# Two graph layers on one core: the node work beside the select stages gets other places in the loop

**Profiler page.** How to read it: one execution, slowest core, us unless ns; L and a number is a source line. 1 busy time by engine, 2 the same in 40 slices (tenths; PEclk the granted TensorE clock), 3 DMA queues, 4 the chain that set the end, 5 groups by cost and what they waited for, 6 DMA issues and landing times. The chain is left out here.

```text
span 9800.8 us, 164617 instructions
## 1 busy us (share of the span) xinstructions
PE 6933.3 (71%) x43325; PEld 5090.6 (52%) x43326; DVE 6204.0 (63%) x13200; ACT 4969.3 (51%) x15752; POOL 4252.6 (43%) x4224
## 2 busy tenths in 40 slices
PE   3787824777777778974777367887887886777294
PEld 2677723555555556853666334444444442556294
DVE  1777765777667766742666767777777785775122
ACT  3444404666666663321555277887887882221031
POOL 0210045777777772002100067777777773331303
PEclk7888857988888888876999778898888896987597
DMA  3421125444444441003211133333333331000365
GB/s 92 111 62 48 51 32 120 112 112 112 113 112 113 112 110 52 27 22 80 60 60 60 52 108 98 95 98 99 95 97 98 95 101 53 11 11 4 112 212 168
DMA packets 490397, 827.82 MB, mean 84 GB/s; under 512 B 156320, under 2 KB 290175, under 8 KB 489000
## 3 DMA queue, kind: packets, MB, share of 16 engines
q0 software_dynamic: 184672, 495.03, 19.0%
q1 hardware_dynamic: 276680, 300.84, 10.6%
q10 hardware_dynamic: 28576, 27.53, 0.8%
HBM read 717.47 MB, written 107.25 MB: 84 GB/s over the span
## 5 line engine op out<-in xcount | busy, mean ns | idle before, releaser
L1881 POOL DMA_INDIRECT agg_got<-table,step_src x1664 | 1751.4, 1053 | 684.6 <-issue 468.6
L1144 POOL DMA_INDIRECT agg_got<-table,step_src x1664 | 1621.8, 975 | 523.5 <-issue 422.1
L1900 ACT ACTIVATE agg_wx<-agg_got,edge 128x65 f32<-128x65 f32 x6656 | 1638.2, 336 | 157.2 <-DMA agg_got<-table,step_src 143.9
L1162 ACT ACTIVATE agg_wx<-agg_got,edge 128x65 f32<-128x65 f32 x4992 | 1255.0, 336 | 782.2 <-DMA agg_got<-table,step_src 716.1
L1210 PE MATMUL pair<-agg_wx,agg_hot 128*128 128x260 f32 x3328 | 1049.9, 450 | 453.5 <-ACT agg_wx L1162 292.2
L2097 PE MATMUL pair<-agg_wx,agg_hot 128*128 128x260 f32 x3328 | 1047.2, 445 | 410.5 <-ACT agg_wx L1900 221.8
L2097 PEld LDWEIGHTS pair<-agg_wx,agg_hot 128*128 128x128 f32 x3328 | 656.7, 213 | 915.8 <-ACT agg_wx L1900 553.3
L549 PEld LDWEIGHTS pair<-select_tab,select_hot 128*128 128x128 bf16 x18816 | 982.6, 104 | 139.0 <-issue 114.5
L549 PE MATMUL pair<-select_tab,select_hot 128*128 128x100 bf16 x18816 | 1009.4, 218 | 61.1 <-DVE select_hot L621 58.5
L1210 PEld LDWEIGHTS pair<-agg_wx,agg_hot 128*128 128x128 f32 x3328 | 679.0, 220 | 676.4 <-ACT agg_wx L1162 455.9
L635 DVE TENSOR_TENSOR select_prod<-pair,select_mask 128x800 f32<-128x800 f32 x392 | 387.0, 987 | 502.9 <-PE pair L549 502.9
(11 more groups left out here) (537 smaller groups left out, 12288.6 us busy)
## 6 DMA issues: line engine op xcount, KB each, us to landing
select_low<-lo_row SPq DMA_DIRECT2D x392, 256.0 KB
exp_w<-in_e_w SPq DMA_DIRECT2D x105, 512.0 KB, 3.3
agg_got<-table,step_src POOLq DMA_INDIRECT x3328, 2.8
slot_x<-zeros ACTq DMA_DIRECT2D x1, 13440.0 KB, 68.3
exp_x<-slot_x SPq DMA_DIRECT2D x105, 128.0 KB
slot_y<-exp_y ACTq DMA_DIRECT2D x105, 128.0 KB, 2.5
table<-proj_t_tab SPq DMA_DIRECT2D x50, 130.0 KB, 1.9
agg<-start_rec SPq DMA_DIRECT2D x2, 3136.0 KB, 11.0
```

Of the source, the lines that this page charges most:

```text
L1144: pool.indirect_dma_start(rows(b["got"][:, step % U, :, :]), None, net.table, bass.IndirectOffsetOnAxis(ap=net.step_src[:, step:step + 1], ...
L1162: ins = act.activation(b["wx"][:, q % RING, i, h, :], b["got"][:, (2 * q + i) % U, h, :], ACT.Copy, scale=net.edge[:, bass.ds((it * PAIRS ...
L1881: pool.indirect_dma_start(rows(b["got"][:, step % U, :, :]), None, net.table, bass.IndirectOffsetOnAxis(ap=net.step_src[:, step:step + 1], ...
L1900: ins = act.activation(b["wx"][:, m % RING, i, h, :], b["got"][:, (2 * m + i) % U, h, :], ACT.Copy, scale=net.edge[:, bass.ds((j * SHARE * ...
```

**Timings so far.**

| | before |
|---|---|
| median of 3 runs | 9807.2 us (9791.36 to 9811.78) |
| profiled execution | 9802.57 us, span 9800.8 us |
| TensorE matmul, weight load | 71%, 52% of the span busy |
| DVE, ACT, GpSimd | 63%, 51%, 43% busy |
| sets of the first select stage, 262.0 to 1270.7 us | 1008.7 us, granted clock 0.83 |
| sets of the second, 4645.0 to 5503.9 us | 858.9 us, granted clock 0.96 |

**Computes.**

```python
# layer 0                                   # layer 1
z = leaky_relu(a1_h[dst, 0] + a2_h[src, 0], NEG_SLOPE)   e = leaky_relu(s_src[src] + s_tgt[tgt], 0.2)
...
K = elu(x @ Wk) + 1.0                       key, value = x @ W_qk[1] + b_qk[1], x @ W_v + b_v
v = x @ Wv                                  sm = softmax(key, axis=nodes)
KV = einsum('nshd,nshv->nhdv', K, v)        lam = einsum('bnd,bne->bde', sm, value)
```

**Patch.** The steps of a tile's chain move to other sets. Before, in the turn of its tile: q = 0 `finish` of the tile before, then `xn` (DVE), `total` of the tile before, then the transposes (TensorE); q = 1 key and value (TensorE); q = 2 `kx` (DVE); after the fourth `high` the copy of the transposes (ACT), and `values` of the tile before ahead of the third. After: q = 0 `xn`; q = 2 the transposes; in the next turn the copy ahead of the fourth `high`, key and value at q = 1 on TensorE (behind `total` of the tile before), `kx` at q = 1, `finish` at q = 3; `values` and `total` one turn later. The first two turns are peeled, and two more steps of the chain stand behind the loop. What each step computes is unchanged.

```diff
 # ACT
-                def body(it, before):
+                def body(it, level):
                     high(it, 0)
                     high(it, 1)
-                    if before:
-                        values(it)
+                    if level >= 2:
+                        values(it - 1)
                     high(it, 2)
+                    if level >= 1:
+                        turned_x(it)
                     high(it, 3)
-                    turned_x(it + 1)
...
+                values(TILES - 1)
+                turned_x(TILES)
                 values(TILES)
 # TensorE
+                def make(n):
+
+                    wait(net, pe, s["xnT"], n)
+                    for k in range(2):
+                        ins = pe.matmul(KV[:, :], xnT2[:, k, :], wkv[:, k, :], start=(k == 0), stop=(first and k == 1))
+                    if not first:
+                        ins = pe.matmul(KV[:, :], net.const("ones")[0:1, :], b["bkv"][0:1, :], start=False, stop=True)
+                    ins.then_inc(s["kv"], 1)
+
+                def side(it, q, level):
+                    if q == 1 and level >= 1:
+                        if level >= 2:
+                            total(it - 1)
+                        make(it)
+                    if q == 2:
                         wait(net, pe, s["xn"], it + 1)
                         turned(pe, net, TR, sd["xn"], 2).then_inc(s["tr"], 1)
...
+                total(TILES - 1)
+                make(TILES)
                 total(TILES)
 # DVE
+                def side(it, q, level):
                     if q == 0:
-                        if before:
-                            finish(it)
                         dve.tensor_scalar(sd["xn"], rows(net.X[:, bass.ds(it, 1), :]), net.rstd[:, bass.ds(it, 1)], net.shift[:, bass.ds(it, 1)],
                                           ALU.mult, ALU.add).then_inc(s["xn"], 1)
...
+                    if q == 1 and level >= 1:
+                        begin(it, level >= 2)
+                    if q == 3 and level >= 1:
+                        finish(it)
...
+                begin(TILES, True)
                 finish(TILES)
```

More of the change, by code:

```diff
@@ L469, in turned_x @@
                     act.activation(sd["xnT"], TR[:, 0:D], ACT.Copy).then_inc(s["xnT"], 1)
-                def body(it, before):
+                def body(it, level):
                     high(it, 0)
                     high(it, 1)
-                    if before:
-                        values(it)
+                    if level >= 2:
+                        values(it - 1)
                     high(it, 2)
+                    if level >= 1:
+                        turned_x(it)
                     high(it, 3)
-                    turned_x(it + 1)
-                body(0, False)
-                with act.Fori(1, TILES) as it:
-                    body(it, True)
+                body(0, 0)
+                body(1, 1)
+                with act.Fori(2, TILES) as it:
+                    body(it, 2)
+                values(TILES - 1)
+                turned_x(TILES)
                 values(TILES)
@@ L523, in total, with body @@
                     ins.then_inc(s["sum"], 1)
-                def side(it, q, before):
-                    if q == 0:
-                        if before:
-                            total(it)
+                def make(n):
[11 more added lines that the diff above has]
+                    if q == 2:
                         wait(net, pe, s["xn"], it + 1)
                         turned(pe, net, TR, sd["xn"], 2).then_inc(s["tr"], 1)
[L531 to L539, removed]
+                def body(it, level):
                     for q in range(U):
@@ L556, in body @@
                             ins.then_inc(s["deg_mm"], 1)
[L557 to L561, removed]
+                        side(it, q, level)
+                body(0, 0)
+                body(1, 1)
+                with pe.Fori(2, SETS // U) as it:
+                    body(it, 2)
+                total(TILES - 1)
+                make(TILES)
                 total(TILES)
@@ L647, in finish, with begin @@
                     ins.then_inc(s["kv_ready"], 1)
-                def side(it, q, before):
+                def begin(n, later):
+                    wait(net, dve, s["kv"], n)
+                    if later:
+                        wait(net, dve, s["sum"], n - 1)
+                    if first:
+                        dve.tensor_scalar(sd["kx"], KV[:, 0:D], 0.0, None, ALU.min).then_inc(s["kx"], 1)
+                    else:
+                        dve.tensor_tensor(sd["kx"], KV[:, 0:D], net.key_top[:, :], ALU.subtract).then_inc(s["kx"], 1)
+                def side(it, q, level):
                     if q == 0:
-                        if before:
-                            finish(it)
                         dve.tensor_scalar(sd["xn"], rows(net.X[:, bass.ds(it, 1), :]), net.rstd[:, bass.ds(it, 1)], net.shift[:, bass.ds(it, 1)],
                                           ALU.mult, ALU.add).then_inc(s["xn"], 1)
[L655 to L662, removed]
+                    if q == 1 and level >= 1:
+                        begin(it, level >= 2)
+                    if q == 3 and level >= 1:
+                        finish(it)
                 def coarse():
@@ L708, in _ @@
                     if lo == 0:
[L709 to L713, removed]
+                        for level in range(2):
+                            for q in range(U):
+                                prepare(level, q + 1)
+                                pick(level, q)
+                                side(level, q, level)
+                    with dve.Fori(max(lo, 2), hi_it if hi_it < end else end - 1) as it:
                         for q in range(U):
@@ L716, in _ @@
                             pick(it, q)
-                            side(it, q, True)
+                            side(it, q, 2)
                     if first and part == 0:
@@ L725, in _ @@
                     pick(SETS // U - 1, q)
-                    side(SETS // U - 1, q, True)
+                    side(SETS // U - 1, q, 2)
+                begin(TILES, True)
                 finish(TILES)
```

**Forecast.** Both select loops were taken to be bound by a TensorE-DVE handover, not by either engine's work. 9807 - 215 - 140 + 10 = 9462 us, between 9410 and 9570 us.

**After the run.** The kernel now needs 4.4% less time.

The kernel takes 9370.6 us (9359.4 to 9377.0, four runs) against 9802.1 us of the kernel before, timed beside it: a ratio of 0.9556 (95% interval 0.9543 to 0.9569), or 431 us less. The profiled execution has a span of 9362.5 us, 438.3 us under that of before.

A forecast was written before the change was run, and what follows sets the result against it.

The forecast's parts named there:

- The main cause: Both select stages: the loop is bound by a handover between TensorE and DVE, not by either engine's work.
- the second stage's 140 us: Second select stage: TensorE's 141.7 us gap ahead of the sums goes, expected to save 140 us.
- the first stage's 215 us: First select stage: nearly all of DVE's 224.2 us of waits for sets come back, 215 us.
- TensorE becomes the bound of the second stage: Second select stage: key and value take 3.1 us a tile, longer than the covering pick, so DVE still waits.
- The longer ends: Behind each select loop a second tile's chain drains, an estimated 5 us a stage, 10 us in all.
- All other stages pass the rest on unchanged: Behind the select stages: barriers pass the remaining saving on to the kernel's end; no size given.
- The way to a slower kernel: Sum, key, value together: half clock holds set 2 back, one us more a turn, about 9910 us; slower had chance 0.04.
- the sum's start: Whole kernel: the time before the change, 9807 us, from which the forecast's savings were subtracted.

**Why the prediction was right in direction and too small.**

The main cause is as forecast, and shown. A turn of the loop takes four sets of edges and, beside them, one tile of nodes; DVE picks each set, that is, it masks and reduces what TensorE made of it. In the old order TensorE met, behind the first set of each turn, the sum over a key that DVE finished only after picking that same set: in a turn of the first select stage it idled 3.65 us there, and then ran at a granted clock of 0.51 for 5.50 us. With this one handover put back into the new order the kernel took 9716.6 us, at a ratio of 0.9904 to the kernel before where the full change stands at 0.9556: (0.9904 - 0.9556) / (1 - 0.9556) = 78% of the gain is lost. The forecast of 9462 us, with a low end of 9410 us, still missed the measured 9370.6 us. What failed are sizes: the second stage's 140 us left out the low clock behind the gap (171 us measured), the first stage's 215 us was low (234 us measured), and the stages that weren't edited, put at nothing, gave back some 25 to 33 us.

- *The first stage gives back nearly all of DVE's 224.2 us of waits for sets, 215 us, and DVE then sets the turn.* The mechanism held: the stage is 234 us shorter, 240 us without its longer end, and DVE waits 1.6 us for sets in the whole stage. The size was 25 us low. It was cut to 215 us although nothing was left to wait for; the stretch read for the waits ended at 1271 us, before the last turns (the whole stage had 229.6 us); and a turn of DVE without its two waits (3.82 and 0.93 us) took 15.7 us of 20.5 us, and takes 15.54 us now.
- *The second stage gives back TensorE's gap ahead of the sums, 140 us.* This is the term that was mis-sized most: the stage is 171 us shorter, 176 us without its longer end. The gap did go, from 141.7 to 4.0 us, but the low clock behind it was not counted. It was in the trace: of two successive turns before, with gaps of 2.96 us each, one ran 4.90 us at a granted clock of 0.66 behind the gap and the other at 1.00, and the turns were 18.5 and 17.0 us long. With the gap filled in the old order, by matmuls that nobody reads, the clock went from 0.96 to 1.00 over the stage and the stage from 858.2 to 831.2 us: 27 us for the clock alone, of the 36 us that the term was short. The other 9 us were not traced.
- *TensorE becomes the bound of the second stage, and DVE still waits there for key and value and for the set behind them.* Right in the main: TensorE works in 602 of 648 us and DVE in 523, and DVE waits 43.6 us at the key's start and 57.3 us for sets; but TensorE waits 47.3 us for DVE's one-hots as well.
- *The longer ends, a second tile's chain behind each loop, cost 10 us.* Right: from the last pick to the last finished key it takes 8.2 and 7.5 us where it took 2.0 us in both stages, 11.7 us more.
- *All other stages pass the rest on unchanged.* This step failed too. The scan and aggregate stage of the second layer, in which nothing was edited, took 2561 and 2554 us in two profiles of the kernel before, and 2509 and 2516 us in two of the kernel after. The granted clock over it is 0.87 before and 0.89 after. The other stretches took 19 and 13 us more in the two pairs of profiles, so that 33 and 25 us are left; two profiles of one kernel differ there by 16 and 24 us, so part of this can be chance. Why the stage is faster stays open.
- *The way to a slower kernel, a half clock where sum, key and value now stand together,* did not come: in the turn shown of the first stage the clock is 1.00 throughout and the sum waits for nothing, and over most of the second stage the clock is 1.00.

Behind the gaps of the two successive turns of the second stage before (length, busy us of TensorE, its weight loads, DVE, ACT and GpSimd with their instructions, granted clock, DMA share, GB/s):

```profile
5001.70:5006.60 4.90, 4.81 (x53) 4.27 (x53) 1.03 (x4) 2.14 (x3) 0.00 (x0) 0.66 0.19 65
...
5020.30:5034.00 13.70, 12.80 (x201) 10.49 (x202) 8.26 (x14) 7.46 (x9) 0.00 (x0) 1.00 0.17 51
```

The select stages alone would have brought 9807 - 234 - 171 = 9402 us, just under the low end of 9410 us. Of the other 31 us, 5 us lie in the sum's start (9807 us, where the kernel before took 9802 us beside the change), and 26 us in what wasn't edited.

The split of the select stages' gain: with 56 matmuls that nobody reads in the gap of each turn, in the old order, the first stage took 909.5 us, so that 108 us belong to the clock and 126 us to the order itself at nearly full clock; in the second it was 27 and 144 us.

In the first stage the mean granted clock was 0.83 with the steps in the old places and 0.99 with the new ones, for the same matmuls. The Trainium skill, "TensorE: Matmul & The Clock Gate", section "Loop structure matters more than you think", says: "Whether your matmuls stay warm is determined by **your loop nest**". This case's traces agree, with the 0.83 and 0.99 just given.

**What to carry to other kernels.**

When two engines work through a loop in order, look for a step whose input the other engine makes only after taking this engine's last result: that is a round trip in each turn. Here it went when the key's finish and its use were placed two sets apart in the loop. Price a TensorE gap by its length and by the slower matmuls behind it: here, in the first stage, the second part was nearly as large as the first (108 and 126 us). And where the order can't be changed, matmuls that nobody reads, put into the gap, show what the clock costs (here 1.2% of the kernel).

**What the runs showed of the hardware.**

- A gap of 1.19 us behind 2.65 us of matmuls that nobody reads left the granted clock at 1.00 (2.4 GHz) over the turn; a gap of 3.65 us was followed by 5.50 us at 0.51, close to the lower level (1.2 GHz). Gaps of 2.96 us were followed by either, 0.66 or 1.00, in two successive turns of one stage.
- An unedited stage of 2.5 ms took 2509 to 2561 us in eight profiles of six programs, and repeated within 8 us for the two programs that were profiled twice. The granted clock over it went from 0.87 in the longest to 0.89 in the shortest. A difference of up to 2% in a stage that wasn't touched can thus come with an edit elsewhere; that it is more than chance rests on two profiles of each of two programs.
